# Local attention layers: the feed-forward deviation between the rotations of q and k, the norms' logarithm ahead of the weight copies, the tables' copy last in its slot

## The chip, the cores and the metric

The kernel runs on one NeuronCore of a Trainium2 chip. The metric is the device time of one execution in microseconds (us). The engines are TensorE (PE), VectorE (DVE), ScalarE (ACT), GpSimd (POOL) and SyncE (SP, which issues the DMAs). Each works through its own queue in order, and they wait for each other by semaphores.

## What is computed

A causal attention layer (4 sequences of 1024 tokens, width 128) stands first; then six deep layers, each of them local attention (16 heads of 64, windows of 32 tokens that look at themselves and the window before) and a gated feed-forward part. The change touches the deep layers alone. Cut to what matters:

```
def attn_layer(x, Wqkv, qs, ksc, Wo):
    q, k, v = split(x @ Wqkv)                      # per head
    q = l2norm(q) * qs
    k = l2norm(k) * ksc
    q = q * cos * scale + rotate_half(q) * sin * scale
    k = k * cos * inv + rotate_half(k) * sin * inv
    return local_attention(q, k, v) @ Wo

def ffn_layer(x, g, bln, W1, b1, W2, b2):
    xn = (x - mean(x)) / sqrt(var(x) + 1e-05) * g + bln
    a, gate = split(xn @ W1 + b1)
    return a * gelu(gate) @ W2 + b2

for i in range(6):
    x = attn_layer(shift_tokens(x), ...) + x
    x = ffn_layer(shift_tokens(x), ...) + x
```

## The kernel before

`deep_layers` works in rounds and slots. A round is one of the 4 sequences of one of the 6 layers, 24 rounds; each has 8 slots, `j` = 0 to 7, one for each block of 128 tokens: 192 slots. What an engine does in a slot is written out by hand in its own `slot` function; semaphores count the slots that a step has done.

In slot `j` of round `n` TensorE projects the next block's q into `pa` and k into `pb`, turns this block's rotated q and k (`turn_qk`, L962) into `ptr`, puts the window mask into `psc` (L970), turns the last block's attention weights (`turn_p`, L1001), computes the scores (L985), projects v (L925 to 927), multiplies the last block's weights with v (`values`, L1022), and projects the last block out (`out_proj`, L1033). For the next block VectorE multiplies the projected q, then k, with the tables of cosine and sine (`rotary`, L1393, four products each: `bys` and `byc` for either half). ScalarE squares q and k (L1171). VectorE sums the squares (L1400), floors them (L1406), and refines the inverse root (`one_newton`, L644, L646, L648) that ScalarE gives as a logarithm and an exponential (`roots`, L1192 and L1194). GpSimd adds the two products (`add`, L1580: q as soon as q's four products are done, k as soon as k's are), scales them by the inverse norm (`scale`, L1587), and normalises the attention weights (`normalise`, L1596). ScalarE further copies the turned q and k (`keep_qk`: qT L1183, kT L1186), and takes the exponentials (L1221). `turn_p` waits for the first copy of kT, since its target is the same half of `ptr`.

The feed-forward part of a half sequence (512 tokens, number `M`, 48 in all) is spread over four slots by `piece`: `k` = 0 in slots 5 and 1 centres and squares it, `k` = 1 in slots 6 and 2 has the deviation, the spread, the normalisation, the gain and the first up projection, `k` = 2 in slots 7 and 3 the other two, `k` = 3 in slots 0 and 4 the down projection. The deviation (`mlp_deviation`) is seven VectorE instructions on `mroot`: three root steps on 128x4 values (`one_newton` again) and four scalings of `ident` (L1464) into `gl` (the name of `rstd` in the profile). TensorE spreads that over the partitions (L1048); ahead of it, it waits for both halves of k's products and squares of the next block (`rot_k`, `sq_k`), because the target `pb` still holds that k. Then come `mlp_normalise` (L1472) on VectorE, `mlp_gain` (L1238) on ScalarE, L1056 on TensorE, the gelu on ScalarE, and the gate (L1477) on VectorE. The gelu needs another table of ScalarE's functions; a table load stands ahead of it and one behind it.

A layer's weights are loaded well ahead into `wqkv_in`. In slot 6 of a layer's last round (`swap`, 5 times) ScalarE takes the next layer's q and k weights (`take_qk`, L1265, four copies) and the tables (`take_rot`, L1271, one copy of 128x2048), and GpSimd computes the weights' low parts (`rest_qk`, L1612), for which TensorE waits ahead of the projection in slot 7. The rotation in slot 7 waits for the tables.

Of the kernel before, what the change touches and what calls it, by code (L numbers as in the profile page):

```python
# [636 lines left out]
BASE = 16  # L637
# [13 lines left out]
def deep_layers(nc, g, hT, ident, identb, tables_d, maskt, wqkv, qsc, ksc, wo, ln_g, ln_b, w1, b1, w2, b2):  # L651
# [14 lines left out]
    with ctx:  # L666
# [66 lines left out]
        w_in = sem("w_in")  # L733
# [429 lines left out]
        def _(act):  # L1163
# [25 lines left out]
            def roots(n, j):  # L1189
                A = n * NB + j  # L1190
                act.wait_ge(norm_step, BASE + NEWTON * A + 1)
                act.activation(nlog[:, :, :], nx[:, :, :], ACT.Ln).then_inc(logged, 1)  # L1192
                act.wait_ge(logged, BASE + A + 1)
                act.activation(rn[:, j % 2, :, :], nlog[:, :, :], ACT.Exp, scale=-0.5).then_inc(rooted, 1)  # L1194
# [13 lines left out]
            def keep_v(n, j, c):  # L1208
                G = n * NB + j
                act.wait_ge(proj_v, BASE + 2 * G + c + 1)  # L1210
                if c == 0:
                    act.wait_ge(v_placed, BASE + 16 * VROWS * G)
                    act.wait_ge(pvd, BASE + 2 * G - 2)
                act.activation(v_s[:, j % 2, c * 512:(c + 1) * 512], pa[:, c, :], ACT.Copy).then_inc(v_kept, 1)
# [48 lines left out]
            def take_qk(l):  # L1263
                for i in range(4):
                    op = act.activation(w_hi[:, i * 512:(i + 1) * 512].rearrange("p (h d) -> p h d", d=HALF),  # L1265
                                        halves(i), ACT.Copy)
                op.then_inc(w_top_qk, 1)

            def take_rot(l):
                act.wait_ge(tabled, BASE + TABLES * (l + 1))  # L1270
                act.activation(rot[:, :, :, :, :].rearrange("p a b c d -> p (a b c d)"),  # L1271
                               rot_next[:, :, :, :, :].rearrange("p a b c d -> p (a b c d)"), ACT.Copy).then_inc(w_rot, 1)
# [12 lines left out]
            def slot(n, j, b, following, ahead=True, body=True, behind=True, feed=True, swap=None, fresh=None):  # L1285
                G = n * NB + j
                na, ja = (n, j + 1) if j + 1 < NB else (n + 1, 0)
                nc_, jc = (n, j - 1) if j > 0 else (n - 1, NB - 1)
                k, M, t = piece(n, j)
                if body:  # L1290
                    keep_qk(n, j, 0)
                if ahead:
                    square(na, ja, 0)
                if body:
                    keep_qk(n, j, 1)
                    if j % 2:
                        keep_halo(n, j)
                if ahead:
                    square(na, ja, 1)
                if behind:  # L1300
                    keep_p(nc_, jc)
                if body:
                    keep_v(n, j, 0)
                if swap is not None and j == 6:
                    act.wait_ge(w_in, BASE + 16 * LOADS * (swap + 1))
                    act.wait_ge(proj_k, BASE + 2 * G + 4)
                    take_qk(swap)
                    act.wait_ge(rot_k, BASE + 2 * G + 4)
                    take_rot(swap)
                if body and j == 0:  # L1310
                    take_x(n, b, 1)
                if body and j == 4 and following is not None:
                    take_x(n + 1, following, 0)
                if ahead:
                    roots(na, ja)
                if feed and k == 0:
                    mlp_square(M)
                if feed and k == 1:
                    mlp_gain(M)
                if feed and k == 2:  # L1320
                    mlp_gelu(M, 1)
                    if behind:
                        keep_o(nc_, jc)
                    if body:
                        keep_v(n, j, 1)
                    if swap is not None and j == 7:
                        act.wait_ge(proj_v, BASE + 2 * G + 2)
                        take_v(swap)
                    mlp_gelu(M, 2)
                    act.preload_act_table_set("natural_log_exp_and_others")  # L1330
                if body:
                    exps(n, j)
                if behind and not (feed and k == 2):
                    keep_o(nc_, jc)
                if body and not (feed and k == 2):
                    keep_v(n, j, 1)
                if feed and k == 0:
                    mlp_roots(M)
                if feed and k == 1:
                    mlp_gelu(M, 0)  # L1340
                    act.preload_act_table_set("natural_log_exp_and_others")
                if fresh is not None and j == 0:
                    act.wait_ge(wod, BASE + G)
                    take_o(fresh)
                if fresh is not None and j == 5:
                    act.wait_ge(f_res, BASE + 2 * n)
                    take_mlp(fresh)
                    act.wait_ge(w_mlp, BASE + fresh + 1)
# [33 lines left out]
        def _(dve):  # L1382
            def rotary(n, j, part):
                A = n * NB + j
                dve.wait_ge(added, BASE + 2 * A - 1 + part)
                dve.wait_ge(scaled, BASE + 2 * A - 3 + part)
                bank = pb if part else pa
                for c in range(2):
                    dve.wait_ge(proj_k if part else proj_q, BASE + 2 * A + c + 1)
                    src = bank[:, c, :].rearrange("p (h d) -> p h d", d=HALF)  # L1390
                    for i, s, dst in ((1, 1 - c, bys[:, part, :]), (0, c, byc[:, j % 2, part, :])):
                        t = rot[:, part, i, j, s * HALF:(s + 1) * HALF].unsqueeze(1).broadcast_to([P, H, HALF])
                        op = dve.tensor_tensor(dst[:, s * 512:(s + 1) * 512].rearrange("p (h d) -> p h d", d=HALF),  # L1393
                                               src, t, ALU.mult)
                    op.then_inc(rot_k if part else rot_q, 1)
# [61 lines left out]
            def mlp_deviation(M):  # L1457
                dve.wait_ge(f_root, BASE + M + 1)
                dve.sem_inc(dve_gate, 1)
                one_newton(dve, mroot[:, 0, :], mroot[:, 1, :], mroot[:, 2, :], root_step, NEWTON * M)  # L1460
                dve.wait_ge(root_step, BASE + NEWTON * (M + 1))
                dve.sem_inc(dve_gate, 1)
                for k in range(GT // P):
                    op = dve.tensor_scalar(rstd[:, k * P:(k + 1) * P], ident[:, :], mroot[:, 0, k:k + 1], -0.5,  # L1464
                                           ALU.mult, ALU.mult)
                op.then_inc(f_rstd, 1)
# [35 lines left out]
            def slot(n, j, b, before, ahead=True, body=True, behind=True, feed=True, swap=None, fresh=None):  # L1502
                na, ja = (n, j + 1) if j + 1 < NB else (n + 1, 0)
                nc_, jc = (n, j - 1) if j > 0 else (n - 1, NB - 1)
                k, M, t = piece(n, j)
                bm = b if j >= 5 else before
                if feed and k == 1:
                    mlp_deviation(M)
                if ahead:
                    if swap is not None and j == 7:  # L1510
                        dve.wait_ge(w_rot, BASE + swap + 1)
                    rotary(na, ja, 0)
                    rotary(na, ja, 1)
                    sums(na, ja, 0)
                    sums(na, ja, 1)
                    floors(na, ja)
                if body:
                    maxima(n, j)
                if ahead:
                    norms(na, ja)  # L1520
                if feed and k != 2:
                    mlp(k, M, bm, t, 0)
                if body:
                    subtract(n, j)
                if feed and k == 2:
                    mlp(k, M, bm, t, 0)
                if body and k != 2:
                    weigh(n, j)
                if feed:
                    if j == 6 and fresh is not None:  # L1530
                        dve.wait_ge(w_mlp, BASE + fresh + 1)
                    mlp(k, M, bm, t, 1)
                if behind:
                    residual(nc_, before if j == 0 else b, jc)
                if body and k == 2:
                    weigh(n, j)
# [299 lines left out]
```

## Time and profile before

| | |
|---|---|
| median of 3 runs | 4280.57 us |
| lowest and highest | 4272.6 and 4281.43 us |
| profiled execution | 4279.11 us |
| its span | 4277.3 us |
| granted TensorE clock, mean share | 0.957 |
| busy: PE, DVE, ACT, POOL | 3796.9, 3200.2, 2633.1, 2213.9 us |
| where the deep layers begin | about 895 us |

The profile is of one execution. Busy time is the time in which an engine runs an instruction; TensorE's weight loads are counted apart from its products, beside which they run. The granted clock is the share of 2.4 GHz that TensorE was given. In a timeline the first number is the start from the beginning of the span, the second the length of the row, and what stands in brackets is the engine's idle time just ahead of it, with the instruction that ended it.

### The profile page before, as it was taken

The page shows a single profiled execution, that of the slowest core. Times are in us where ns is not written, and L with a number is a line of the kernel's source. Part 1 is how long each engine was busy: PE and PEld are TensorE (multiplying, and loading weights), DVE is VectorE, ACT ScalarE, POOL GpSimd, SP SyncE. Part 2 cuts the span into 40 slices and gives each one's busy share as a digit, 9 for nine tenths or more (in the row PEclk, how much of TensorE's full clock was granted, in tenths as well). Part 3 has the DMA queues.
Part 4 walks back from the last instruction along what each step waited for, and adds up shares of the span by engine and source line. Part 5 has one row for each costly group of instructions (what it writes and reads, how often), then busy time and mean ns, then how long its engine had stood idle before and what let it go on. Part 6 is the DMA issues. An engine that isn't in the chain of part 4 may idle for free. (4 is left out here: it accounts for less than half of the span.)

```text
span 4277.3 us, 154300 instructions
## 1 busy us (share of the span) xinstructions
PE 3796.9 (89%) x66640; PEld 2679.7 (63%) x66640; DVE 3200.2 (75%) x6075; ACT 2633.1 (62%) x4625; POOL 2213.9 (52%) x1128
## 2 busy tenths in 40 slices
PE   4488888649999999999999999999999999999997
PEld 2134333337777677776767767777767777677774
DVE  7466666457888787887878877788877887778874
ACT  2045444436677666767666666667676676667664
POOL 0200000046666666666666666666766667666662
PEclk7599999969999999999999999999999999999998
DMA  2322321013222222221232212321213222122222
GB/s 85 52 36 31 40 34 21 21 50 84 52 56 52 52 74 65 54 52 49 52 84 59 52 49 52 84 58 51 52 49 87 54 54 52 49 53 55 52 52 72
DMA packets 161064, 233.62 MB, mean 55 GB/s; under 512 B 43158, under 2 KB 69396, under 8 KB 158612
## 3 DMA queue, kind: packets, MB, share of 16 engines
q1 hardware_dynamic: 160404, 223.89, 21.6%
q8 instruction: 528, 8.65, 0.9%
q14 instruction: 132, 1.08, 0.1%
HBM read 49.31 MB, written 10.49 MB: 14 GB/s over the span
## 5 line engine op out<-in xcount | busy, mean ns | idle before, releaser
L1580 POOL TENSOR_TENSOR byc<-byc,bys 128x1024 f32<-128x1024 f32 x384 | 913.0, 2378 | 492.1 <-DVE byc L1393 488.7
L1587 POOL TENSOR_TENSOR qkr<-byc,rn 128x1024 f32<-128x1024 f32 x384 | 722.4, 1902 | 316.1 <-DVE rn L648 316.1
L566 DVE TENSOR_REDUCE mx<-p_max 128x1 f32<-128x512 f32 (+3 forms) x768 | 393.8, 553 | 207.1 <-PE p_max L416 165.3
L1022 PEld LDWEIGHTS ptr<-pT,v_win 64*64 64x64 f32 x18432 | 394.5, 135 | 218.0 <-issue 217.4
L1596 POOL TENSOR_TENSOR pr<-pr,rsum 128x1024 f32<-128x1024 f32 x192 | 365.5, 1904 | 301.2 <-DVE rsum L1439 301.2
L1603 POOL TENSOR_TENSOR xs_lo<-h_t,xs_hi 64x512 fp32r<-64x512 f32 x96 | 112.6, 1173 | 773.7 <-ACT xs_hi L1260 769.9
L553 ACT ACTIVATE p_t<-p_exp 128x1024 f32<-128x1024 f32 (+1 forms) x320 | 291.6, 937 | 348.7 <-PE p_exp L442 184.8
L1400 DVE TENSOR_REDUCE ss<-sq 128x16 f32<-128x1024 f32 x384 | 448.7, 1210 | 0.9 <-ACT sq L1171 0.9
L1022 PE MATMUL ptr<-pT,v_win 64*64 64x32 f32 x18432 | 438.0, 221 | 3.2 <-issue 3.0
L1033 PEld LDWEIGHTS psc<-oT,wo_s 128*128 128x128 f32 x3072 | 373.4, 195 | 84.6 <-issue 83.8
L1183 ACT ACTIVATE qT<-ptr 128x512 f32<-128x512 f32 x384 | 209.0, 596 | 333.9 <-PE ptr L962 325.2
L962 PE MATMUL ptr<-ident,qkr 128*128 128x128 f32 x3072 | 400.3, 273 | 5.9 <-POOL qkr L1587 4.7
L962 PEld LDWEIGHTS ptr<-ident,qkr 128*128 128x128 f32 x3072 | 361.7, 142 | 60.1 <-POOL qkr L1587 5.4
L1033 PE MATMUL psc<-oT,wo_s 128*128 128x128 f32 x3072 | 385.7, 279 | 8.8 <-ACT oT L1227 8.8
L925 PE MATMUL pa<-w_hi,xs_hi 128*128 128x512 f32 x768 | 357.8, 466 | 40.0 <-POOL w_lo L1612 28.0
L413 PE MATMUL p_max<-k_stack,q_stack 96*128 96x512 bf16 (+3 forms) x768 | 246.0, 353 | 144.9 <-DVE mx L566 71.9
L985 PE MATMUL psc<-kT,qT 64*32 64x64 f32 (+1 forms) x24576 | 336.1, 224 | 11.8 <-issue 11.5
L985 PEld LDWEIGHTS psc<-kT,qT 64*32 64x32 f32 x24576 | 269.6, 106 | 119.7 <-issue 87.5
L1001 PE MATMUL ptr<-ident,pr 128*128 128x128 f32 x1536 | 248.6, 285 | 107.7 <-ACT kT L1186 103.0
L1435 DVE TENSOR_REDUCE psumr<-pr 128x16 f32<-128x1024 f32 x192 | 234.3, 1220 | 136.2 <-ACT pr L1221 136.2
L1056 PE MATMUL pb<-cen,w_s 128*128 128x512 f32 x576 | 299.0, 643 | 25.8 <-ACT cen L1238 24.5
L1477 DVE SCALAR_TENSOR_TENSOR gl<-pb,vec,gl 128x512 f32<-128x512 f32 x144 | 107.7, 748 | 279.7 <-ACT gl L1245 263.4
(160 smaller groups left out, 8649.8 us busy)
## 6 DMA issues: line engine op xcount, KB each, us to landing
v_win<-v_s SPq DMA_DIRECT2D x768, 128.0 KB
v_win<-v_s SPq DMA_DIRECT2D x768, 64.0 KB
q_stack<-qk_parts SPq DMA_DIRECT2D x144, 64.0 KB
k_stack<-qk_parts SPq DMA_DIRECT2D x144, 64.0 KB
wqkv_in<-in_L_ffn_Wqkv SPq DMA_DIRECT2D x6, 1536.0 KB
qk_parts<-parts SPq DMA_DIRECT2D x16, 384.0 KB, 2.9
rot_next<-c_rotary SPq DMA_DIRECT2D x6, 1024.0 KB
fs<-h_t SPq DMA_DIRECT2D x48, 128.0 KB, 2.3
```

The source lines that it names most:

```text
L553: act.activation(pt[:, K % 3, h, 0:w], p_exp[:, h % 2, 0:w], ACT.Exp).then_inc(ex_done, 1)
L566: dve.tensor_reduce(mx[:, c0 // 512, h, I:I + 1], p_max[:, n % 2, 0:c1 - c0], X, ALU.max)\
L925: pe.matmul(out, xs_hi[:, tok], w_hi[:, cols], start=True, stop=False)
L962: mm = pe.transpose(ptr[:, half, c * P:(c + 1) * P], qkr[:, part, s:s + P], ident[:, :])
L985: mm = pe.matmul(psc[W * r:W * r + W, s, at + skip:at + WIN], qT[64 * s:64 * s + 64, p, W * r:W * r + W], kT[64 * s:64 * s + 64, p, k0 + W ...
L1022: mm = pe.matmul(ptr[64 * s:64 * s + 64, a, pp * P + W * r:pp * P + W * r + W], v, pT[at:at + 64, s, pp, W * r:W * r + W], start=True, sto ...
L1033: mm = pe.matmul(psc[:, 0, 0:P], wo_s[:, c, :], oT[:, c, :], start=(c == 0), stop=(c == CH - 1))
L1056: pe.matmul(pb[:, 1 - s, :], w1_s[:, s * FC + c, :], xg[:, :], start=True, stop=True)\
L1400: dve.tensor_reduce(ss[:, part, :], sq[:, part, :].rearrange("p (h d) -> p h d", d=HD), X, ALU.add)\
L1580: pool.tensor_tensor(byc[:, j % 2, part, :], byc[:, j % 2, part, :], bys[:, part, :], ALU.add).then_inc(added, 1)
L1587: pool.tensor_tensor(qkr[:, part, :].rearrange("p (h s d) -> p h s d", s=2, d=HALF), byc[:, j % 2, part, :].rearrange("p (s h d) -> p h s ...
L1596: pool.tensor_tensor(p, p, rsum[:, :, :].rearrange("p s h -> p (s h)").unsqueeze(2).broadcast_to([P, H, WIN]), ALU.mult).then_inc(p_normed, 1)
```

## The change

VectorE's `mlp_deviation` stood first in slots 2 and 6 and now stands between `rotary` of q and `rotary` of k. In the slots that take weights, ScalarE's `roots` stands ahead of `take_qk`, and `take_rot` behind the second copy of v, ahead of the gelu. Waits move with their steps.

```diff
@@ scalar engine, slot
                 if body:
                     keep_v(n, j, 0)
-                if swap is not None and j == 6:
-                    act.wait_ge(w_in, BASE + 16 * LOADS * (swap + 1))
-                    act.wait_ge(proj_k, BASE + 2 * G + 4)
-                    take_qk(swap)
-                    act.wait_ge(rot_k, BASE + 2 * G + 4)
-                    take_rot(swap)
                 if body and j == 0:
                     take_x(n, b, 1)
                 if body and j == 4 and following is not None:
                     take_x(n + 1, following, 0)
                 if ahead:
                     roots(na, ja)
+                if swap is not None and j == 6:
+                    act.wait_ge(w_in, BASE + 16 * LOADS * (swap + 1))
+                    act.wait_ge(proj_k, BASE + 2 * G + 4)
+                    take_qk(swap)
                 if feed and k == 0:
                     mlp_square(M)
...
                 if body and not (feed and k == 2):
                     keep_v(n, j, 1)
+                if swap is not None and j == 6:
+                    act.wait_ge(rot_k, BASE + 2 * G + 4)
+                    take_rot(swap)
                 if feed and k == 0:
                     mlp_roots(M)
@@ vector engine, slot
-                if feed and k == 1:
-                    mlp_deviation(M)
                 if ahead:
                     if swap is not None and j == 7:
                         dve.wait_ge(w_rot, BASE + swap + 1)
                     rotary(na, ja, 0)
+                if feed and k == 1:
+                    mlp_deviation(M)
+                if ahead:
                     rotary(na, ja, 1)
                     sums(na, ja, 0)
                     sums(na, ja, 1)
```

VectorE at the beginning of the first slot with a deviation, before (`h_t` is the residual, `pa` holds q and `pb` k, `gl` is the deviation's result):

```order
L1446 TENSOR_TENSOR h_t<-h_t,psc 128x128
L644 TENSOR_TENSOR mroot<-mroot 128x4
L646 TENSOR_TENSOR mroot<-mroot 128x4
L648 SCALAR_TENSOR_TENSOR mroot<-mroot 128x4
L1464 TENSOR_SCALAR gl<-ident,mroot 128x128 x4
L1393 TENSOR_TENSOR bys<-pa,rot 128x512
L1393 TENSOR_TENSOR byc<-pa,rot 128x512
L1393 TENSOR_TENSOR bys<-pa,rot 128x512
L1393 TENSOR_TENSOR byc<-pa,rot 128x512
L1393 TENSOR_TENSOR bys<-pb,rot 128x512
```

And the same place in the changed kernel, where lines from here on carry a number that is one higher:

```order
L1447 TENSOR_TENSOR h_t<-h_t,psc 128x128
L1394 TENSOR_TENSOR bys<-pa,rot 128x512
L1394 TENSOR_TENSOR byc<-pa,rot 128x512
L1394 TENSOR_TENSOR bys<-pa,rot 128x512
L1394 TENSOR_TENSOR byc<-pa,rot 128x512
L644 TENSOR_TENSOR mroot<-mroot 128x4
L646 TENSOR_TENSOR mroot<-mroot 128x4
L648 SCALAR_TENSOR_TENSOR mroot<-mroot 128x4
L1465 TENSOR_SCALAR gl<-ident,mroot 128x128 x4
L1394 TENSOR_TENSOR bys<-pb,rot 128x512
```

The four products of q have moved ahead of the deviation; k's stay behind it.

ScalarE in the first slot that takes weights, before, from the copy of v on (`w_hi` are the weights, `rot` the tables, `nlog` and `rn` the norms' root, `cen` the gain, `gl` the gelu):

```order
L1214 ACTIVATE v_s<-pa 128x512
L1265 ACTIVATE w_hi<-wqkv_in 128x512 x4
L1271 ACTIVATE rot<-rot_next 128x2048
L1192 ACTIVATE nlog<-nx 128x32
L1194 ACTIVATE rn<-nlog 128x32
L1238 ACTIVATE cen<-cen,vec 128x512
L1221 ACTIVATE pr<-pr 128x512 x2
L1227 ACTIVATE oT<-ptr 128x512 x2
L1214 ACTIVATE v_s<-pa 128x512
L1245 ACT_TABLE_LOAD
L1245 ACTIVATE gl<-pb,vec 128x512
```

And in the changed kernel:

```order
L1214 ACTIVATE v_s<-pa 128x512
L1192 ACTIVATE nlog<-nx 128x32
L1194 ACTIVATE rn<-nlog 128x32
L1265 ACTIVATE w_hi<-wqkv_in 128x512 x4
L1238 ACTIVATE cen<-cen,vec 128x512
L1221 ACTIVATE pr<-pr 128x512 x2
L1227 ACTIVATE oT<-ptr 128x512 x2
L1214 ACTIVATE v_s<-pa 128x512
L1271 ACTIVATE rot<-rot_next 128x2048
L1245 ACT_TABLE_LOAD
L1245 ACTIVATE gl<-pb,vec 128x512
```

The root has moved ahead of the weight copies, and the table copy from behind them to the place ahead of the gelu's table load.

## Rows read from the trace of the kernel before

**Rows 1.** The page: busy time, share of the span and instructions of each engine.

```profile
PE 3796.9 (89%) x66640; PEld 2679.7 (63%) x66640; DVE 3200.2 (75%) x6075; ACT 2633.1 (62%) x4625; POOL 2213.9 (52%) x1128
```

**Rows 2.** Timeline of TensorE, an ordinary slot 6: start, length, what, idle before.

```profile
2199.93 0.63 PE L1001 MATMUL ptr<-ident,pr 128*128 128x128 f32 x4 [1.01 <-ACT kT L1186]
...
2203.35 1.12 PE L1048 MATMUL pb<-gl,one 128*128 128x512 f32 x2
...
2207.42 1.98 PE L1056 MATMUL pb<-cen,w_s 128*128 128x512 f32 x4
...
2216.07 0.63 PE L1001 MATMUL ptr<-ident,pr 128*128 128x128 f32 x4
```

**Rows 3.** Timeline of VectorE, the same slot.

```profile
2194.00 0.29 DVE L1446 TENSOR_TENSOR h_t<-h_t,psc 128x128 f32<-128x128 f32 x1 [1.13 <-PE psc L1033]
2194.20 0.64 DVE L644 TENSOR_TENSOR mroot<-mroot 128x4 f32<-128x4 f32 x1
...
2196.19 0.69 DVE L1393 TENSOR_TENSOR bys<-pa,rot 128x512 f32<-128x512 f32 x1
...
2198.58 0.69 DVE L1393 TENSOR_TENSOR bys<-pb,rot 128x512 f32<-128x512 f32 x1
...
2205.22 0.69 DVE L1472 TENSOR_TENSOR cen<-cen,pb 128x512 f32<-128x512 f32 x1
```

**Rows 4.** Timeline of ScalarE, the same slot and the beginning of the next.

```profile
2199.20 1.08 ACT L1186 ACTIVATE kT<-ptr 128x512 f32<-128x512 f32 x2
...
2201.09 0.60 ACT L1171 ACTIVATE sq<-pb 128x512 f32<-128x512 f32 x1 [0.32 <-DVE byc L1393]
...
2215.33 1.09 ACT L1186 ACTIVATE kT<-ptr 128x512 f32<-128x512 f32 x2
```

**Rows 5.** Timeline of GpSimd, the same slot.

```profile
2192.93 1.90 POOL L1596 TENSOR_TENSOR pr<-pr,rsum 128x1024 f32<-128x1024 f32 x1 [0.18 <-DVE rsum L1439]
2198.75 4.78 POOL L1580 TENSOR_TENSOR byc<-byc,bys 128x1024 f32<-128x1024 f32 x2 [3.92 <-DVE byc L1393]
```

**Rows 6.** Timelines of VectorE and GpSimd, a slot that takes weights.

```profile
3098.26 0.30 DVE L644 TENSOR_TENSOR nt<-rn 128x32 f32<-128x32 f32 x1 [2.92 <-ACT rn L1194]
3098.59 1.18 DVE L646 TENSOR_TENSOR nt<-nt,nx 128x32 f32<-128x32 f32 x1
...
3096.00 4.93 POOL L1612 TENSOR_TENSOR w_lo<-wqkv_in,w_hi 128x512 fp32r<-128x512 f32 x4 [1.89 <-ACT w_hi L1265]
```

**Rows 7.** Tile nt and line 1406, whole kernel: ns, least/median/most, first and last start.

```profile
L646 DVE TENSOR_TENSOR nt<-nt,nx x192: 191/192/1250, 920.1 to 4194.1; 128x32 f32<-128x32 f32 x192
...
L1406 DVE TENSOR_SCALAR nx<-ss x192: 182/215/1980, 919.0 to 4192.6; 128x32 f32<-128x32 f32 x192
```

**Rows 8.** Timeline of VectorE, the slot before (no deviation): q's products behind the residual.

```profile
2179.44 0.69 DVE L1393 TENSOR_TENSOR bys<-pa,rot 128x512 f32<-128x512 f32 x1 [0.50 <-PE pa L927]
```

**Rows 9.** Timelines of TensorE, ScalarE and VectorE, the slot that takes weights.

```profile
3090.52 0.63 PE L1001 MATMUL ptr<-ident,pr 128*128 128x128 f32 x4 [0.77 <-ACT kT L1186]
...
3102.48 3.31 PE L1056 MATMUL pb<-cen,w_s 128*128 128x512 f32 x4 [4.40 <-ACT cen L1238]
...
3112.80 0.63 PE L1001 MATMUL ptr<-ident,pr 128*128 128x128 f32 x4
...
3093.75 2.17 ACT L1265 ACTIVATE w_hi<-wqkv_in 128x512 fp32r<-128x512 f32 x4
3095.82 1.90 ACT L1271 ACTIVATE rot<-rot_next 128x2048 f32<-128x2048 f32 x1
...
3101.61 0.81 ACT L1238 ACTIVATE cen<-cen,vec 128x512 f32<-128x512 f32 x1 [3.51 <-DVE cen L1472]
...
3107.03 0.75 DVE L1477 SCALAR_TENSOR_TENSOR gl<-pb,vec,gl 128x512 f32<-128x512 f32 x1 [2.02 <-ACT gl L1245]
```

**Rows 10.** A long gap of TensorE in another slot, and the granted clock (PEclk) after it.

```profile
1477.15 0.63 PE L1001 MATMUL ptr<-ident,pr 128*128 128x128 f32 x4 [2.08 <-ACT kT L1186]
...
1478.00:1482.00 4.00, 4.00 (x124) 2.99 (x103) 3.96 (x4) 2.65 (x5) 4.00 (x2) 0.57 0.01 4
```

## Prediction

> **What bounds the kernel now.** First the page: TensorE (PE) is busy for 89% of the span, the other engines for 52 to 75% [rows 1], so the question for each moved step is whether it delays TensorE. Then the timeline of one ordinary slot of this kind, slot 6 of a round in the middle (a slot is one 128-token block), engine by engine [rows 2 to 5]. TensorE is idle there for 1.01 us only, ahead of its first turning of the weights, which waits for ScalarE's first copy of kT; that copy stands behind the squares of q, which wait for q's products on VectorE, and those start at 2196.19 because the deviation's seven instructions run first, 2194.20 to 2196.19 [rows 2 to 4]. At the spread (L1048), and at the first feed-forward product (L1056), TensorE does not wait. Of 48 deviations 47 stand in a slot with rotary work (the last stands in the tail and does not move). In 5 of them, slot 6 of a layer's last round, ScalarE also takes the next layer's weights [rows 9]: from one first turning of the weights to the next that slot takes 3112.80 - 3090.52 = 22.28 us, the ordinary one 2216.07 - 2199.93 = 16.14.
>
> **The port.** Before costing the move, who holds what. In the weight-taking slot VectorE's second root step (L646, on 128x32 values) takes 1.18 us, and ends at 3099.77, about where one of four 1.23 us instructions of GpSimd (POOL) ends [rows 6]; its median is 0.192, its longest 1.250 [rows 7]. The floor (L1406) has a median of 0.215 and a maximum of 1.980 [rows 7]. The deviation's own first step, on 128x4 values, takes 0.64 us, and ends at 2194.84, just as GpSimd's normalisation ends (2192.93 + 1.90) [rows 3, 5]. The products run at 0.69 beside GpSimd's additions [rows 3, 5]: they read PSUM. So a small VectorE step whose operands all lie in SBUF is held until the GpSimd instruction that runs beside it ends. The Trainium skill (SBUF — State Buffer, "Who interferes with whom") states it as a lock: a VectorE instruction with two SBUF inputs contends with a GpSimd one that reads SBUF, and whichever starts first holds the pair for its whole length. It speaks against this change. Without it the sum would be that of the fastest rival.
>
> **Part one: the deviation between q's and k's products, 42 ordinary slots.** Nothing is added or removed: three root steps and four scalings move past four products.
> - q's products start when pa is there, 0.50 after the residual, as in the slot before [rows 8]: 2194.00 + 0.29 + 0.50 = 2194.79. Four at 0.60 apart end at 2194.79 + 1.80 + 0.69 = 2197.28.
> - Gain: kT's first copy can start when TensorE has turned k, about 2198.1, not 2199.20 [rows 4]; TensorE's 1.01 us gap goes. It reaches the spread at 2203.35 - 1.01 = about 2202.3 [rows 2].
> - GpSimd's q addition starts 0.08 after q's last product ends, as it does now (2198.75 against 2197.98 + 0.69, the fourth product standing 0.60 ahead of the row at 2198.58) [rows 3, 5]: 2197.36. Two additions take 4.78, so one 2.39: until 2199.75. The deviation's first step starts 0.60 after the last product's start, 2197.19, and takes some 0.16 if free (0.64 now less the held part); the second starts at about 2197.40, after GpSimd has the port. It is held until 2199.75. Third step and four scalings: the whole deviation now takes 1.99, of which 0.48 is the first step's hold; about 1.1 of the remaining 1.51 stands behind the second step. k's products then start at about 2200.9, not 2198.58: 2.3 us late.
> - How far the price could go: 0.1 if nothing is held (the 1.51 stands between the products as it stood ahead of them); at most 2.3 + 0.5 if another step is caught. I take 2.3, since the hold is what the nearest rows show.
> - Who waits: k's last product ends at 2203.4, the last square 0.60 later at 2204.0 (now 2201.69 [rows 4]). TensorE's spread waits for both halves of k's squares, so it goes at 2204.05, where TensorE was ready at 2202.3: a new wait of 1.8 us in the place of one of 1.0, net +0.7.
> - Behind k's squares stand, on ScalarE, the copies of the turned weights, v, and the logarithm; behind k's products stand, on VectorE, the sums, the floor, the maxima, the norms, the normalisation L1472 and the subtraction. All go 2.3 late: L1472 at 2207.55 instead of 2205.22, its gain on ScalarE 0.81 long, ready at 2209.1. TensorE reaches L1056 at 2207.42 + 0.7 = 2208.1 and waits another 1.0: +1.7.
> - The next slot: exponentials, gelu, gate, residual and q's products are 2.3 late; kT's copy starts at 2215.33 + 2.3, its first half is there 0.6 later, 2218.25; TensorE would be at its turning at 2216.07 + 1.7 = 2217.8 and waits 0.5. Net +2.2. From there TensorE is the one that is waited for, ScalarE's longer gaps take up the rest, and no later wait gives anything back.
> 42 x 2.2 = +92 us. The masking product, the scores and k's projection cost nothing more: they stand ahead of the new wait and need only q's results. GpSimd's q addition comes 1.4 earlier and is no gain, since k's addition (rot_k) now ends at 2205.85 and the floor waits for that.
>
> **Part two: the logarithm ahead of the weight copies, 5 slots.** Now the copies (2.17) and the table copy (1.90) stand ahead of the root; VectorE waits 2.92 for it, then two of its steps are held by GpSimd's low parts, the gain L1238 starts at 3101.61, and TensorE has been idle for 4.40 us and runs on at a lower clock: four products in 3.31 us, 1.98 in an ordinary slot [rows 2, 6, 9]. With the change, and with part one's 2.3 us in it: floor at 3096.5, root at 3097.0, copies until 3099.15; the norms run before the low parts start, the gain starts at 3099.15, 2.46 earlier. TensorE's gap shrinks to some 1.3. The table copy now stands ahead of the gelu: the gate goes at 3107.03 - 2.46 + 1.90 = 3106.5, residual and q's products right behind it at 3107.4 (2.5 long), square 0.6, kT's first copy 0.6: TensorE turns the weights at 3111.1, not 3112.80: -1.7. TensorE must also wait for the low parts (3099.3 + 4.93 = 3104.2) before the next layer's q, and then for GpSimd's scaling; that ends sooner than the chain above. GpSimd's low parts start 3.3 later than now (3096.00), which uses up its slack and no more. 5 x -1.7 = -8 us. The table copy last in the slot costs 1.90 on ScalarE and ends at about 3104.5 (the gelu and its table load, 2.0 together, stand between it and the gate); its reader, q's products of slot 7, comes 2.9 later. Alone, without part one's 2.3, part two would give about -4 a slot, -20.
>
> **Sum.** The profiled execution took 4279.11 us (span 4277.3, 1.8 around it): 4279 + 92 - 8 = 4363. The median of the runs shown is 4280.57, 1.5 more: **4364 us**.
>
> **Rivals.**
> 1. The same, and the clock: a wait of 1.8 us at the spread. A gap of 2.08 us is followed here by a mean grant of 0.57 over four microseconds [rows 10], close to half, 1.2 instead of 2.4 GHz. That loses 0.43 x 4 = 1.7 us of TensorE's work, of which the 1.0 us wait at L1056 takes up the most: +0.7 a slot, 42 x 0.7 = +29, 4393 us. For it: the two gaps are nearly of a length. Against: this one is shorter, and TensorE is busy on both sides of it. Chance 0.18.
> 2. The hold is there and is covered: TensorE pays for the spread alone (+0.7) and ScalarE and VectorE regain the rest. 4279 + 42 x 0.7 - 5 x 3 = 4293, 4295 with the median. Against: L1472 has no slack ahead of L1056 beyond 0.7. Chance 0.07.
> 3. The other side: nothing is held. The deviation starts 0.17 before GpSimd's addition, so it may have the port first, and the scalings may not ask for it at all. It decides at the second root step: if that ends 0.2 after the first, k's products start where they do now (2198.7), the 1.0 us gap is gained, and the unchanged chain over L1472 and kT gives 0.5 or more of it back: 0.1 to 0.5 a slot, 42 x 0.3 = -13, with part two's -20: 4247 with the median. The skill's lock (same section) goes to whoever starts first, which leaves this open, and gives this time if VectorE keeps it. Against: in the weight-taking slot GpSimd's next instruction takes the port in the 0.04 us between two root steps [rows 6]. Chance 0.12.
>
> **How the numbers follow.** Forecast 0.63, rivals 0.18, 0.07, 0.12. The forecast's own spread: 1.5 to 3.0 a slot, and part two between -20 and 0, gives 4324 to 4406. The range adds rivals 1 and 2 and leaves out rival 3: 4295 to 4410. A measurement tells 0.2%, 8.6 us, from no change. Faster is rival 3, 0.12; the same 0.02, which lies between the cases; slower 0.86.
>
> **What would show it.** In the changed profile: the deviation's L646 at 2.3 us instead of 0.16, in 42 or more of 48; k's products some 4.3 us behind q's last one's start; a TensorE wait ahead of L1048 of 1.8 us for ScalarE's squares, of about 1.0 ahead of L1056, and none ahead of the first turning of the weights in slots 2 and 6; in the weight-taking slots TensorE's idle time ahead of L1056 under 2 us, and root steps of 0.2. L646 at 0.16 there makes the forecast wrong.

## The result and the profile after

| | before | after |
|---|---|---|
| median | 4277.88 us (4 runs) | 4378.41 us (4 runs, 4366.01 to 4394.35) |
| ratio | | 1.0238, 95% interval 1.0192 to 1.0284 |
| span of the profiled execution | 4277.3 us | 4388.9 us |
| granted TensorE clock, mean share | 0.957 | 0.946 |

The changed kernel is slower by 100 us. The whole of it lies in the slots with a deviation and the ones right behind them: from round 1 on they take 1622.6 us together before and 1736.1 after, the slots between them 1500.9 and 1500.6. First the deviation's steps: the profile's rows by tile, here of `mroot` in the changed kernel (ns: least, median, most; then first and last start).

```profile
L1465 DVE TENSOR_SCALAR gl<-ident,mroot x192: 278/282/289, 1027.9 to 4353.6; 128x128 f32<-128x128 f32 x192
...
L644 DVE TENSOR_TENSOR mroot<-mroot x48: 152/154/162, 1025.0 to 4352.3; 128x4 f32<-128x4 f32 x48
L646 DVE TENSOR_TENSOR mroot<-mroot x48: 161/2362/2370, 1025.2 to 4352.5; 128x4 f32<-128x4 f32 x48
L648 DVE SCALAR_TENSOR_TENSOR mroot<-mroot x48: 161/164/165, 1027.6 to 4352.7; 128x4 f32<-128x4 f32 x48
```

And the same step in the kernel before:

```profile
L646 DVE TENSOR_TENSOR mroot<-mroot x48: 161/162/164, 1020.5 to 4240.7; 128x4 f32<-128x4 f32 x48
```

The second root step (L646) has a median of 2362 ns where it had 162, on four values a partition. All but one of the 48 are held; the one that is not stands in the tail, where GpSimd has nothing to add. The first step, which used to be held by the end of the normalisation [rows 3, 5], runs free. The timeline of VectorE in a deviation slot of the changed kernel (start, length, what, idle time before):

```profile
2372.93 0.29 DVE L1447 TENSOR_TENSOR h_t<-h_t,psc 128x128 f32<-128x128 f32 x1 [1.14 <-PE psc L1033]
2373.73 0.69 DVE L1394 TENSOR_TENSOR bys<-pa,rot 128x512 f32<-128x512 f32 x1 [0.52 <-PE pa L927]
...
2375.54 0.68 DVE L1394 TENSOR_TENSOR byc<-pa,rot 128x512 f32<-128x512 f32 x1
2376.13 0.15 DVE L644 TENSOR_TENSOR mroot<-mroot 128x4 f32<-128x4 f32 x1
2376.32 2.37 DVE L646 TENSOR_TENSOR mroot<-mroot 128x4 f32<-128x4 f32 x1
2378.72 0.16 DVE L648 SCALAR_TENSOR_TENSOR mroot<-mroot 128x4 f32<-128x4 f32 x1
2379.04 0.88 DVE L1465 TENSOR_SCALAR gl<-ident,mroot 128x128 f32<-128x128 f32 x4 [0.15 <-DVE mroot L648]
2379.83 0.68 DVE L1394 TENSOR_TENSOR bys<-pb,rot 128x512 f32<-128x512 f32 x1
...
2386.45 0.69 DVE L1473 TENSOR_TENSOR cen<-cen,pb 128x512 f32<-128x512 f32 x1
...
2409.36 0.29 DVE L1447 TENSOR_TENSOR h_t<-h_t,psc 128x128 f32<-128x128 f32 x1 [0.67 <-PE psc L1033]
```

GpSimd in the same slot:

```profile
2376.30 2.37 POOL L1582 TENSOR_TENSOR byc<-byc,bys 128x1024 f32<-128x1024 f32 x1 [2.48 <-DVE byc L1394]
2382.39 2.36 POOL L1582 TENSOR_TENSOR byc<-byc,bys 128x1024 f32<-128x1024 f32 x1 [3.72 <-DVE byc L1394]
```

GpSimd's addition of q starts at 2376.30 and ends at 2378.67; VectorE's L646 starts 0.02 us after it and ends 0.02 after it. k's products start 6.90 us behind the residual (2379.83 - 2372.93), 4.58 before [rows 3]. TensorE's rows, the same slot:

```profile
2377.78 0.63 PE L1001 MATMUL ptr<-ident,pr 128*128 128x128 f32 x4
...
2383.04 1.10 PE L1048 MATMUL pb<-gl,one 128*128 128x512 f32 x2 [1.77 <-DVE byc L1394]
...
2388.05 1.98 PE L1056 MATMUL pb<-cen,w_s 128*128 128x512 f32 x4 [0.89 <-ACT cen L1238]
...
2397.20 0.63 PE L1001 MATMUL ptr<-ident,pr 128*128 128x128 f32 x4 [0.43 <-ACT kT L1186]
```

The gap of 1.01 us ahead of the first turning of the weights is gone, and in its place stand 1.77 ahead of the spread, 0.89 ahead of L1056, and 0.43 in the next slot. The 1.77 is put down to VectorE's last product, but that ended at 2382.30 (its row starts 1.79 behind k's first and is 0.68 long); what ended at 2382.94, 0.1 ahead of the spread, is ScalarE's last square of k, in the timeline of ScalarE:

```profile
2382.34 0.60 ACT L1171 ACTIVATE sq<-pb 128x512 f32<-128x512 f32 x1 [0.54 <-DVE byc L1394]
```

From one residual to the second after it (a deviation slot and its successor) this place takes 2409.36 - 2372.93 = 36.43 us. The same stretch before, from 2194.00 [rows 3] to this row of VectorE's timeline, takes 34.23:

```profile
2228.23 0.29 DVE L1446 TENSOR_TENSOR h_t<-h_t,psc 128x128 f32<-128x128 f32 x1 [0.67 <-PE psc L1033]
```

Below, such a stretch of two slots is called a pair. From the starts of the residuals over rounds 1 to 23, pairs fall in three kinds. Before: 41 ordinary ones, median 34.3 us, and 5 that take weights, mean 40.8. After: 22 in which the record of the clock shows no fall, median 36.4, 19 in which it does, mean 38.8, and the 5, mean 38.9. Before, only one of the 41 showed a fall. In 18 of the 19 the fall begins within 1.8 us of the spread's start, right behind the new wait. One of them, TensorE's rows:

```profile
2453.30 1.46 PE L1048 MATMUL pb<-gl,one 128*128 128x512 f32 x2 [1.76 <-DVE byc L1394]
...
2459.99 3.78 PE L1056 MATMUL pb<-cen,w_s 128*128 128x512 f32 x4
```

And the busy time of each engine in two stretches of 13 us, the one without and the one with a fall (PE, PEld, DVE, ACT, POOL, then the granted clock, the DMA share and GB/s):

```profile
2383.00:2396.00 13.00, 12.07 (x180) 9.21 (x181) 10.11 (x20) 10.09 (x18) 7.41 (x4) 1.00 0.17 47
2453.00:2466.00 13.00, 12.70 (x155) 8.63 (x156) 7.88 (x15) 8.81 (x15) 7.66 (x4) 0.61 0.12 31
```

The wait is the same 1.76 us, the granted share behind it 0.61 instead of 1.00, most of the stretch at 1.2 GHz; L1056's four products take 3.78 us, not 1.98. Whether a fall follows differs from slot to slot with the same wait.

Last, ScalarE, GpSimd and TensorE in the slot of the changed kernel that takes weights, where [rows 9] stood before:

```profile
3169.66 0.23 ACT L1194 ACTIVATE rn<-nlog 128x32 f32<-128x32 f32 x1
3169.80 2.17 ACT L1265 ACTIVATE w_hi<-wqkv_in 128x512 fp32r<-128x512 f32 x4
3171.88 0.80 ACT L1238 ACTIVATE cen<-cen,vec 128x512 f32<-128x512 f32 x1
...
3175.06 1.91 ACT L1271 ACTIVATE rot<-rot_next 128x2048 f32<-128x2048 f32 x1
...
3172.05 4.96 POOL L1614 TENSOR_TENSOR w_lo<-wqkv_in,w_hi 128x512 fp32r<-128x512 f32 x4 [2.72 <-ACT w_hi L1265]
...
3172.73 1.98 PE L1056 MATMUL pb<-cen,w_s 128*128 128x512 f32 x4 [1.00 <-ACT cen L1238]
...
3177.07 0.50 PE L925 MATMUL pa<-w_hi,xs_hi 128*128 128x512 f32 x1 [0.56 <-POOL w_lo L1614]
```

The root is done before the copies, TensorE's gap ahead of L1056 is 1.00 us instead of 4.40, and L1056 runs at full clock, 1.98 instead of 3.31. A new wait of 0.56 for the low parts stands ahead of the next layer's q. The gap of 1.00 stands in three of the five such slots; in the other two the clock fell at the spread, and TensorE does not wait ahead of L1056.

### The profile page after: what moved, and what is told of

The parts are those of the page before. It is cut to its first block and busy times, and to the rows that moved or that the text cites. A ratio compares the mean times of both kernels' runs of the same rounds, so it can differ in the third digit from the quotient of the medians.

```text
span 4388.9 us, 154045 instructions
## 1 busy us (share of the span) xinstructions
PE 3836.7 (87%) x66385; PEld 2713.8 (62%) x66640; DVE 3275.1 (75%) x6075; ACT 2627.8 (60%) x4625; POOL 2211.8 (50%) x1128
## 5 line engine op out<-in xcount | busy, mean ns | idle before, releaser
L1022 PEld LDWEIGHTS ptr<-pT,v_win 64*64 64x64 f32 x18432 | 420.0, 141 | 229.1 <-issue 228.2
L1022 PE MATMUL ptr<-pT,v_win 64*64 64x32 f32 x18432 | 465.2, 227 | 4.4 <-issue 4.3
L1056 PE MATMUL pb<-cen,w_s 128*128 128x512 f32 x576 | 312.0, 668 | 24.4 <-ACT cen L1238 23.2
L1171 ACT ACTIVATE sq<-pb 128x512 f32<-128x512 f32 x384 | 218.1, 593 | 186.7 <-DVE byc L1394 186.7
L1394 DVE TENSOR_TENSOR bys<-pa,rot 128x512 f32<-128x512 f32 x384 | 260.6, 679 | 91.2 <-PE pa L927 57.8
```

What stands on the lines that cost most here:

```text
L1022: mm = pe.matmul(ptr[64 * s:64 * s + 64, a, pp * P + W * r:pp * P + W * r + W], v, pT[at:at + 64, s, pp, W * r:W * r + W], start=True, sto ...
L1056: pe.matmul(pb[:, 1 - s, :], w1_s[:, s * FC + c, :], xg[:, :], start=True, stop=True)\
```

## The experiments

Each ratio is against the kernel before, run on the same chip in turn.

**The deviation alone.** ScalarE's slot as before; of the change only this stays:

```diff
-                if feed and k == 1:
-                    mlp_deviation(M)
                 if ahead:
...
                     rotary(na, ja, 0)
+                if feed and k == 1:
+                    mlp_deviation(M)
+                if ahead:
                     rotary(na, ja, 1)
```

> Part one alone: the deviation between q's and k's products, ScalarE as before. If the hold of the second root step by GpSimd's q addition is the cause, every one of the 47 moved deviations costs 2.2 us and some more where the TensorE clock falls behind its 1.8 us wait at the spread: 4278 + 47 x 2.2 + about 20 = 4380 to 4410 us, slower than the changed kernel by some 15 to 25 us, with L646 on mroot at 2.3 us in 47 of 48. If the reordered root and copies on ScalarE cost the time instead, this kernel stays within 4270 to 4290.

Measured: 4409.98 us, ratio 1.0308 (1.0290 to 1.0326). L646 is held in 47 of 48. The 5 pairs that take weights are at 43.5 us, 2.7 worse than before. The slowdown is this part's, and more than all of it. The distance to the changed kernel is 32 us, more than the 15 to 25 expected. For the weight-taking pairs the two parts add up: 2.7 worse here, 4.5 better with ScalarE's part alone (below), and 1.9 better with both.

**ScalarE's part alone.** The deviation first in its slot again:

```diff
+                if feed and k == 1:
+                    mlp_deviation(M)
                 if ahead:
...
                     rotary(na, ja, 0)
-                if feed and k == 1:
-                    mlp_deviation(M)
-                if ahead:
                     rotary(na, ja, 1)
```

> Part two alone: the root ahead of the weight copies, the table copy last, the deviation first in its slot as before. My theory gives about -4 us in each of 5 slots: 4250 to 4265 us, with TensorE's gap ahead of L1056 in those slots falling from 4.4 to under 2 us. The rival, that TensorE then waits as long for the weights' low parts, which GpSimd starts later, gives 4273 to 4283.

Measured: 4258.99 us, ratio 0.9958 (0.9945 to 0.9971). The 5 pairs take 36.3 us, 4.5 less than before; 5 x 4.5 = 23, of which 18 is seen. The other pairs stay at 34.3. The rival, a wait of the same length for the low parts, falls.

**GpSimd's addition waits for the deviation.** The changed kernel with one wait more:

```diff
                 if ahead:
+                    if k == 1 and M >= 0:
+                        pool.wait_ge(f_rstd, BASE + M + 1)
                     add(na, ja, 0)
```

> The changed kernel, with GpSimd's q addition made to wait until the deviation of that slot is done. If the hold is the cause, L646 on mroot falls from 2.36 to 0.16 us, k's products start 1.9 to 2.2 us sooner after q's, TensorE's 1.8 us wait at the spread goes, and the time is 4235 to 4260 us, no slower than part two alone. If it is the order alone that costs (seven instructions between q and k, k's products and all behind them late), the time stays above 4340.

Measured: 4250.76 us, ratio 0.9943 (0.9928 to 0.9959). The order of VectorE's instructions is the changed kernel's; only GpSimd starts later. VectorE's timeline in a deviation slot:

```profile
2314.01 0.15 DVE L644 TENSOR_TENSOR mroot<-mroot 128x4 f32<-128x4 f32 x1
2314.20 0.16 DVE L646 TENSOR_TENSOR mroot<-mroot 128x4 f32<-128x4 f32 x1
2314.39 0.16 DVE L648 SCALAR_TENSOR_TENSOR mroot<-mroot 128x4 f32<-128x4 f32 x1
2314.71 0.87 DVE L1465 TENSOR_SCALAR gl<-ident,mroot 128x128 f32<-128x128 f32 x4 [0.16 <-DVE mroot L648]
2315.50 0.68 DVE L1394 TENSOR_TENSOR bys<-pb,rot 128x512 f32<-128x512 f32 x1
```

The rival falls: the place between q and k costs nothing by itself, and a wait of 1.5 us more for GpSimd makes the kernel 128 us faster (4378.41 - 4250.76, in different series of runs; 1.0238 against 0.9943 by the ratios). Its pairs are at 34.2 us, no better than with the deviation first: TensorE's gap of 1.01 us goes, and in this slot and the next it waits 0.49 ahead of L1056 and 0.43 for kT in its place. Against ScalarE's part alone (0.9958) the two intervals overlap.

**Only the scalings between q and k.** `mlp_deviation` is cut in two; the root steps go back ahead of q's products:

```diff
+                if feed and k == 1:
+                    mlp_root(M)
                 if ahead:
...
                     rotary(na, ja, 0)
                 if feed and k == 1:
-                    mlp_deviation(M)
+                    mlp_scalings(M)
                 if ahead:
                     rotary(na, ja, 1)
```

> The changed kernel with the three root steps back ahead of q's products and only the four scalings (L1464 of before, SBUF to SBUF, one tensor input) between q and k. The scalings start 0.17 us before the q addition. If such an instruction is held as well, one of them stands until the addition ends, k's products are some 2 us late and the time is 4340 to 4390 us. If only two-input steps are held, or the scalings keep the port, they take 0.9 us together and the time is 4240 to 4265.

Measured: 4338.40 us, ratio 1.0147 (1.0131 to 1.0162), a little under the range for a held scaling. In 47 slots the second of the four scalings takes 2.4 us, and ends within 0.09 us of GpSimd's addition; the first starts ahead of the addition and runs free. By tile:

```profile
L1467 DVE TENSOR_SCALAR gl<-ident,mroot x192: 273/277/2427, 1025.6 to 4299.3; 128x128 f32<-128x128 f32 x192
...
L646 DVE TENSOR_TENSOR mroot<-mroot x48: 161/163/166, 1022.9 to 4298.2; 128x4 f32<-128x4 f32 x48
```

So a step with one tensor input, SBUF to SBUF, is held too. Its pairs are at 36.0 us, 1.8 over before, and only 2 show a fall of the clock, neither right behind the wait at the spread, which is 1.28 us long here: 41 x 1.8 - 5 x 2.7 (its weight-taking pairs are at 38.1) = 60, measured 61. This run is a loss from the hold alone, nearly without the clock's part.

**The root ahead, the tables right behind the weights; and the root behind, the tables last.** ScalarE's part in halves, both with the deviation first. The first:

```diff
                     take_qk(swap)
+                    act.wait_ge(rot_k, BASE + 2 * G + 4)
+                    take_rot(swap)
...
-                if swap is not None and j == 6:
-                    act.wait_ge(rot_k, BASE + 2 * G + 4)
-                    take_rot(swap)
```

> Part two split: the root ahead of the weight copies, but the table copy right behind them; the deviation first, as before. The 5 weight-taking slots with their successor take 40.8 us in the kernel before and 36.3 with the whole of part two. If the root's wait behind the copies (with the two held root steps) is what cost, this kernel has most of the gain, 36.3 to 38 us a pair and 4255 to 4268 us; the gain L1238 then waits 1.9 us for the table copy. If it is the place of the table copy that matters, the pair stays above 39.5 and the time above 4270.

The second:

```diff
-                if ahead:
-                    roots(na, ja)
                 if swap is not None and j == 6:
                     act.wait_ge(w_in, BASE + 16 * LOADS * (swap + 1))
                     act.wait_ge(proj_k, BASE + 2 * G + 4)
                     take_qk(swap)
+                if ahead:
+                    roots(na, ja)
```

> The other half: the root behind the weight copies as before, only the table copy moved to the end of the slot. The root comes 1.9 us sooner than before but its steps still run beside GpSimd's low parts, so two or three of them are held by 1 us each. Expected: a pair of 38 to 39.5 us, 4262 to 4275 us, and L646 on nt still with a maximum of about 1.2 us. If the table copy is the whole of it, the pair is 36.3 and the time 4255 to 4262.

Measured: 4256.32 us, 0.9954 (0.9940 to 0.9969), pairs of 36.3; and 4274.68, 0.9992 (0.9979 to 1.0004), pairs of 40.2, worse than the 38 to 39.5 expected. The root's place is the whole gain. The place of the table copy is worth 0.6 us in a pair with the root behind, and nothing with it ahead.

The reason is the port again. With the root behind the copies VectorE's three root steps run beside GpSimd's low parts, and TensorE's next product waits and then runs at the lower clock:

```profile
3089.80 0.87 DVE L644 TENSOR_TENSOR nt<-rn 128x32 f32<-128x32 f32 x1 [1.12 <-ACT rn L1194]
3090.70 1.19 DVE L646 TENSOR_TENSOR nt<-nt,nx 128x32 f32<-128x32 f32 x1
3091.92 1.18 DVE L648 SCALAR_TENSOR_TENSOR rn<-nt,rn 128x32 f32<-128x32 f32 x1
...
3094.60 3.78 PE L1056 MATMUL pb<-cen,w_s 128*128 128x512 f32 x4 [3.18 <-ACT cen L1238]
```

With the root ahead of them the same three steps take 0.18, 0.19 and 0.19 us, the wait ahead of L1056 is 1.2, and L1056 takes 1.98. All five such slots of either kernel show these steps and waits; L1056's length varies with the clock.

**q's addition in two instructions.** The changed kernel, in the slots with a deviation:

```diff
+                pieces = 2 if part == 0 and (j - 1) % 4 == 2 else 1
+                for i in range(pieces):
+                    at = slice(i * IN // pieces, (i + 1) * IN // pieces)
+                    op = pool.tensor_tensor(byc[:, j % 2, part, at], byc[:, j % 2, part, at], bys[:, part, at], ALU.add)
+                op.then_inc(added, 1)
```

> The changed kernel, with q's addition on GpSimd in two instructions of half the length in the slots with a deviation. If the hold lasts for one GpSimd instruction, L646 on mroot ends when the first half ends (1.2 us instead of 2.36), and the next step (L648) is then held by the second half, 1.1 to 1.2 us instead of 0.16: k's products hardly sooner, 4365 to 4400 us. If VectorE gets the port between the halves, L648 stays at 0.16 and the time falls by 42 x 1.1, to about 4320.

Measured: 4382.34 us, 1.0244 (1.0217 to 1.0270). By tile:

```profile
L646 DVE TENSOR_TENSOR mroot<-mroot x48: 163/1269/1274, 1031.9 to 4342.7; 128x4 f32<-128x4 f32 x48
L648 DVE SCALAR_TENSOR_TENSOR mroot<-mroot x48: 161/1199/1203, 1033.2 to 4342.9; 128x4 f32<-128x4 f32 x48
```

The two halves on GpSimd in one such slot, and VectorE's two steps beside them:

```profile
2307.97 2.50 POOL L1585 TENSOR_TENSOR byc<-byc,bys 128x512 f32<-128x512 f32 x2 [2.52 <-DVE byc L1394]
...
2307.99 1.26 DVE L646 TENSOR_TENSOR mroot<-mroot 128x4 f32<-128x4 f32 x1
2309.29 1.20 DVE L648 SCALAR_TENSOR_TENSOR mroot<-mroot 128x4 f32<-128x4 f32 x1
```

The hold lasts for one GpSimd instruction. VectorE's next step, which needs the result of the one ahead of it, starts 0.04 us after that one ends, and by then GpSimd's second half has the port: two holds of half the length. Shorter instructions on GpSimd did not help this chain of small dependent steps.

**k's copies ahead of q's squares.** The version with the waiting addition, and on ScalarE in even slots:

```diff
+                if body and j % 2 == 0:
+                    keep_qk(n, j, 1)
                 if ahead:
                     square(na, ja, 0)
-                if body:
+                if body and j % 2:
                     keep_qk(n, j, 1)
-                    if j % 2:
-                        keep_halo(n, j)
+                    keep_halo(n, j)
```

> A version that might beat both: the changed kernel with GpSimd's q addition waiting for the deviation, and in the even slots ScalarE copies the turned k before it squares the next q. TensorE's wait of 1.14 us ahead of the first turning of the weights, in slots 0 and 4 (46 of them), stands behind those squares. If that wait is on the chain, a slot 0 or 4 gets up to 1 us shorter: 4251 - 25 to 45 = 4205 to 4230 us. If the squares, now later, hold up the second half of v's projection instead, the time stays at 4245 to 4270.

Measured: 4252.85 us, 0.9945 (0.9926 to 0.9964): a miss. TensorE's wait of 1.14 us in slots 0 and 4 does go, and one of 0.8 us for oT, ahead of the output projection, comes up. Here the gap only moved to another place in TensorE's queue.

**The wait filled.** The changed kernel, with work put ahead of TensorE's wait (the first half of v is projected three times, each time from new, so the values are the same):

```diff
+                if ahead and c == 0 and j in (2, 6):
+                    for _ in range(2):
+                        product(pa[:, c, :], j, 2 * IN + c * 512)
                 product(pa[:, c, :], j, 2 * IN + c * 512).then_inc(proj_v, 1)
```

> The changed kernel, with TensorE projecting the first half of v three times instead of once in slots 2 and 6 (the same result each time): 1.4 us of work ahead of its 1.77 us wait for k's squares, which leaves a wait of some 0.4. The held step stays (L646 at 2.36), so the direct 2.16 us a slot stays. If the rest of the loss is the clock that falls behind the wait in 19 of 41 slots, nearly no slot shows a fall, the half-clock time in the deep layers drops from 171 to under 60 us, and the kernel is faster by doing more: 4350 to 4368 us. If the clock's fall costs nothing beside the wait, the time stays at 4378 or rises.

> The changed kernel once more, beside the one with the filled wait and on the same chip: 4366 to 4394 us as before, with a fall of the clock behind the wait in a third to a half of the slots.

Measured on one chip: 4354.59 us, 1.0171 (1.0157 to 1.0185), with the wait filled; 4393.93 us, 1.0251 (1.0233 to 1.0269), the changed kernel again. The first does 288 more products of 512 columns and is 39 us faster. What is left of the wait at the spread (L1051 in this kernel):

```profile
2367.95 1.10 PE L1051 MATMUL pb<-gl,one 128*128 128x512 f32 x2 [0.36 <-issue]
```

Their mean clocks, by the view of the cores (us from first to last instruction, then the clock), with the wait filled and for the changed kernel again:

```profile
core 0: 4352.8 us, clock 0.963
```

```profile
core 0: 4406.7 us, clock 0.940
```

A mean share of 0.963 is 4352.8 x 0.037 x 2 = 322 us at half clock, 0.940 is 529; most of the 322 lies ahead of the deep layers, and in the 41 ordinary pairs the record of the clock has 3 us at half clock in the one and 198 in the other. Ordinary pairs: 40 at 36.4 and 1 with a fall in the one; 16 at 36.4 and 25 with a fall, mean 38.8, in the other. The direct price is the same in both, the clock's part is gone in one. The changed kernel fell more often than expected of its second showing, in 25 of 41 and not in a third to a half, and its five runs (4381.0 to 4408.51) reach beyond the expected 4366 to 4394; the profiled one is the slowest of them.

## Why the prediction was right, and where it was not

**The port.** Forecast: the second root step is held by q's addition, 2.3 us, in 42 or more. It is 2.36 in 47. That it is a hold for the length of GpSimd's instruction is shown by two runs from two sides: without the overlap 0.16, with half the instruction 1.27. The Trainium skill (SBUF — State Buffer, "Who interferes with whom") has the shared pair of ports go for a whole instruction to whoever starts first; the trace agrees, GpSimd being 0.02 us ahead of L646, and VectorE's free first step 0.17 ahead of GpSimd.

**Part one.** The steps, forecast and measured: k's products 6.9 us behind the residual (2200.9 - 2194.00), 6.90; the wait at the spread 1.8, 1.77; at L1056 1.0, 0.89; in the next slot 0.5, 0.43; together 2.2 a slot, 36.42 - 34.26 = 2.16 by the medians of the pairs. The order costs nothing by itself, as the run with the waiting addition shows. The sum of 92 us was 42 x 2.2; ordinary pairs without a fall give 41 x 2.16 = 89.

**Part two.** Forecast -1.7 in each of 5 slots, -8 together, and -4 alone; measured 38.9 - 40.8 = -1.9, -10, and -4.5 alone. The steps hold but for one: TensorE was to find the low parts ready, and it waits 0.56 us for them, though the pair ends no later for it. I had not asked which half of the part brings the gain; it is the root's place alone.

**The clock** is where the forecast's own sum falls short. It says 4364, with the granted clock as before, and put the clock's fall in a rival with a chance of 0.18 (4393). It fell behind the new wait in 19 of the 41 pairs of the profiled execution and in 25 of the repeated one. The term that was put at nothing: the direct price gives 89 - 10 = 79 us, the profiled execution is 112 longer by its span, and 19 x (38.8 - 36.4) = 46 covers the rest and 13 more. The 13 are a matter of medians: the ordinary pairs before have a mean of 34.6, not 34.3, and by the means, 37.6 and 34.6, the sum is 41 x 3.0 - 10 = 113. By the runs on one chip the clock's part is 39 us. The rival's form was wrong as well: it has +0.7 in every slot, since the wait at L1056 would take up the loss. Where the clock falls, it costs 2.4; in the others nothing. The median, 4378, lies between the forecast and the rival. Its four runs bear the clock out: those at 4366 us had mean shares of 0.956 and 0.953, those at 4391 and 4394 had 0.946 and 0.944.

**The other rivals.** That the hold is covered (4295) is excluded by the pairs; that nothing is held (4247) is not what happened, but its time is right for the case: with the hold taken away by one wait the kernel is at 4251, and its 0.1 to 0.5 a slot has become nothing that can be measured.

What stays open: which of the slots see the clock fall. The wait is the same 1.76 us in both kinds. Its length matters, as far as these runs go: right behind the shorter waits at the same place, mostly 1.28 us with only the scalings moved and 0.36 with the wait filled, no fall begins in any of the 41 pairs.

## What to carry to other kernels

Before a small VectorE step is moved, look at what GpSimd runs at the new place: a step of 0.16 us whose operands lie in SBUF waits for the end of a 2.4 us instruction if that is there first, while the products from PSUM passed here, at 0.69 us each beside GpSimd's additions. The remedy that worked here is a wait on GpSimd's side, where there is slack. A wait that is moved within TensorE's queue has two prices, its length and what it does to the clock: here the wait of 1.8 us cost more than 0.8 over the one of 1.0 that it replaced. Of a reorder in two parts, time the parts apart: here the part worth keeping (-0.4%) was hidden under the other. The kernel with both parts and the one wait has the lowest ratio of all (0.9943), but its interval overlaps those of ScalarE's part alone (0.9958) and of the root's move alone (0.9954), so these runs do not show that moving the deviation gains anything.

## What the runs showed of the hardware that I had not expected

A scaling with one tensor input, 128x128 float32 from SBUF to SBUF, is held by GpSimd's addition like the two-input steps (2427 ns at most, 277 in the median). The floor in [rows 7], up to 1980 ns with one tensor input, had been a sign of it. TensorE's clock can fall behind a wait of 1.76 us and need not: 19 and 25 of 41. Work without use in the place of the wait, 1.4 us of it in 48 slots, made the kernel 39 us faster.
